# A sequential scan over ranks of neighbours: all 25 tiles in one rank instead of five groups of five

### What is the reference?

```python
def mobius_add(x, y):
    x2 = jnp.sum(x * x, axis=-1, keepdims=True)
    y2 = jnp.sum(y * y, axis=-1, keepdims=True)
    xy = jnp.sum(x * y, axis=-1, keepdims=True)
    num = (1.0 + 2.0 * xy + y2) * x + (1.0 - x2) * y
    den = 1.0 + 2.0 * xy + x2 * y2
    return num / jnp.maximum(den, EPS)
...
    messages = mobius_add(x[src], -x[dst])
    def body(out, em):
        m, idx = em
        return (out.at[idx].set(mobius_add(out[idx], m)), None)
    total, _ = jax.lax.scan(body, out0, (messages, dst))
...
    agg = jax.ops.segment_sum(edge_attr, receivers, num_segments=x.shape[0])   # fourth layer
```

### What does the change do?

The scan goes over all 25 tiles for each rank. Since the nodes are sorted, the groups run out of edges one after the other; `phases` loops over the turns that all five groups share, then over those that only the first four, three, two or one have, and then over the turns of the first tile alone. Each rank's row buffer holds 25 tiles, the slot lists are loaded in two halves of two ranks for each group, the product with the node's own row has one buffer instead of two, and `us` is gone: ScalarE scales `O` in place. VectorE's product for the next rank is issued behind the product with the running sum. Between ScalarE and VectorE the work of a rank is handed over in pieces of five tiles. The attribute sums take one tile per rank, are kept in seven PSUM banks, and are copied out at the end of the stage.

```diff
+                        s.link(dve.tensor_tensor(ctl[:, TB:TB + NGRP], ctl[:, FB + 1:FB + 1 + NGRP], ctl[:, FB:FB + NGRP],
+                                                 ALU.subtract))
+                        s.link(dve.tensor_tensor(ctl[:, PB:PB + NGRP - 1], ctl[:, FB + NGRP:FB + NGRP + 1]
+                                                 .to_broadcast([1, NGRP - 1]), ctl[:, FB + 1:FB + NGRP], ALU.subtract))
...
-                rows, slot, slots_in, rows_in, rows_free, marker = pass_memory(c2, MW)
-                prod = [sb(f"dot_prod{i}", [P, G, D], F32, c2) for i in range(2)]
-                us = sb("us", [P, G, D], F32, c2)
+                rows = [sb(f"rank_rows{q}", [P, NTILE, MW], F32, c2) for q in range(RB)]
+                slot = [sb(f"half_slots{h}", [P, NGRP, 2 * G], I32, c2) for h in range(2)]
...
+                prod = sb("dot_prod", [P, NTILE, D], F32, c2)
...
+                def phases(eng, body, before_lone=None):
+
+
+                    fb = bounds(eng, FB, NGRP + 1, [0, *range(1, NGRP + 1)], unit_hi)
+                    lone = bounds(eng, LONE, 1, [1], [unit_hi[1]])[0]
+                    turns = bounds(eng, TB, NGRP, [1] * NGRP, [unit_hi[g + 1] - unit_hi[g] for g in range(NGRP)])
+                    over = [None, *bounds(eng, PB, NGRP - 1, [NGRP - m for m in range(1, NGRP)],
+                                          [unit_hi[NGRP]] * (NGRP - 1))]
+                    top = NLIST - 1
+
+                    def where(w):
+                        return lambda g, more: nc.s_assert_within(w + fb[g] + lone + more if g else w + more, 0, top)
+
+                    def phase(m, lo, hi):
+                        with eng.Fori(lo, hi) as w:
+                            before = m * w + over[m] if m < NGRP else m * w
+                            body(m, m * G, w, before, before, where(w))
+
+                    phase(NGRP, 0, turns[NGRP - 1])
+                    for m in range(NGRP - 1, 0, -1):
+                        with eng.If(turns[m] < turns[m - 1]):
+                            phase(m, turns[m], turns[m - 1])
+                    if before_lone:
+                        before_lone(turns[0])
+                    with eng.Fori(0, lone) as v:
+                        body(1, 1, turns[0] + v, None, fb[NGRP] + v, where(turns[0] + v), v, fb[NGRP])
+                    return fb[NGRP] + lone
...
+                        def attr(t, q):
+                            for m in range(QT):
+                                at = sp.value_load(block_at[0:1, bass.ds(QT * t + m, 1)], min_val=0, max_val=E - ROOM)
+                                sp.wait_ge(added, QT * t + m + 2)
+                                sp.sem_inc(marker, 1)
+                                sp.dma_start(attr_rows[:, m], edge_attr[bass.ds(at, ROOM)].rearrange("(c p) d -> p c d", p=P)
+                                             ).then_inc(attr_in[m], 16)
+
+                        def load(h, g, at):
+                            sp.dma_start(slot[h][:, g, :], slot_node[bass.ds(at, 1), :, 2 * G * h:2 * G * (h + 1)]
+                                         .rearrange("o p k -> (o p) k")).then_inc(slots_in[h], 16)
+
+                        def body(m, n, u, before, _, at, v=None, base=None):
+                            for q in range(RB):
+                                sp.wait_ge(rows_in[q], (16 * G) * before + 16 * n if v is None
+                                           else (16 * G) * base + 16 * v + 16)
+                                sp.sem_inc(marker, 1)
+                                if q % 2:
+                                    for g in range(m):
+                                        load(q // 2, g, at(g, 1))
+                                if v is None:
+                                    with sp.If(u < HOT_UNITS):
+                                        attr(tile_of(u, q), q)
...
+                        def body(m, n, u, _, before, at, v=None, base=None):
+                            for q in range(RB):
+                                if q % 2 == 0:
+                                    pool.wait_ge(slots_in[q // 2], 16 * before + 16 * NGRP)
+                                pool.wait_ge(rows_free[q], u + 1)
+                                pool.sem_inc(marker, 1)
+                                for k in range(n):
+                                    at_k = (q % 2) * G + k % G
+                                    pool.indirect_dma_start(
+                                        rows[q][:, k, :], None, m_tab,
+                                        bass.IndirectOffsetOnAxis(ap=slot[q // 2][:, k // G, at_k:at_k + 1], axis=0)
+                                    ).then_inc(rows_in[q], 16)
+
+                        phases(pool, body)
...
+                        def body(m, n, u, _, before, at, v=None, base=None):
+                            def pieces(count, q, done, op):
+                                for g in range(m):
+                                    if count is not None:
+                                        act.wait_ge(count, (RB * NGRP) * u + (NGRP * q + g + 1))
+                                    for k in range(g * G, min(n, (g + 1) * G)):
+                                        a = op(k)
+                                    a.then_inc(done, 1 if g + 1 < m else NGRP - g)
+
+                            def dot_sums(q):
+                                pieces(prod_in, q, dotted,
+                                       lambda k: act.activation(prod[:, k, :], prod[:, k, :], ACT.Copy,
+                                                                accum_out=sdd[q % 2][:, 1, k:k + 1]))
+
+                            dot_sums(0)
                             for q in range(RB):
+                                if q + 1 < RB:
+                                    dot_sums(q + 1)
                                 act.wait_ge(scale_in, u * RB + (q + 1))
-                                for k in range(n):
-                                    a = act.activation(us[:, k, :], O[:, g * G + k, :], ACT.Copy,
-                                                       scale=ab[:, 0, k:k + 1])
-                                a.then_inc(scaled, 1)
-                                if q + 2 < RB:
-                                    dot_sums(g, u, n, q + 2)
-                                elif g:
-                                    dot_sums(g, u + 1, n, q + 2 - RB)
-
-                        sweep(act, body, before=widen)
-                        take(NGRP - 1)
-                        act.wait_ge(summed, NGRP)
+                                pieces(None, q, scaled,
+                                       lambda k: act.activation(O[:, k, :], O[:, k, :], ACT.Copy, scale=ab[:, 0, k:k + 1]))
+                                if v is None:
+                                    with act.If(u < HOT_UNITS):
+                                        widen(tile_of(u, q), q)
+
+                        phases(act, body, rest_of_attr(act, widen))
...
+                            def dots(q):
+                                dve.wait_ge(rows_in[q], (16 * G) * before + 16 * n if v is None
+                                            else (16 * G) * base + 16 * v + 16)
+                                for g in range(m):
+                                    if q == 1:
+                                        dve.wait_ge(dotted, (RB * NGRP) * u + (g + 1))
+                                    k = slice(g * G, min(n, (g + 1) * G))
+                                    TT(prod[:, k, :], rows[q][:, k, 0:D], X[:, k, :],
+                                       ALU.mult).then_inc(prod_in, 1 if g + 1 < m else NGRP - g)
...
+                            def against_sum(q):
+                                return s.go(TT(junk[:, 0:n, :], rows[q][:, 0:n, 0:D], O[:, 0:n, :], ALU.mult))
...
+                                t = s.go(dve.tensor_reduce(sums[:, 1, 0:n], junk[:, 0:n, :], AX.X, ALU.add))
+                                if q == 0:
+                                    for _ in message(0):
+                                        pass
...
+                                    dve.wait_ge(scaled, (RB * NGRP) * u + (NGRP * q + g + 1))
+                                    for k in range(g * G, min(n, (g + 1) * G)):
+                                        t = s.go(STT(out=O[:, k, :], in0=R[:, k, 0:D], scalar=bab[:, 0, k:k + 1],
+                                                     in1=O[:, k, :], op0=ALU.mult, op1=ALU.add))
+                                        next(side, None)
...
+                            dots(0)
+                            for q in range(RB):
+                                t = against_sum(q)
+                                if q + 1 < RB:
+                                    dots(q + 1)
+                                add_message(q, t, message(q + 1) if q + 1 < RB else iter(()))
```

(174 more changed lines are left out.)

144 lines of the change are left out of this document (99 added, 45 removed).

### Where does the old version spend its time?

One profiled execution on the slowest core, in us unless ns is written; L12 is line 12 of the kernel. 1 busy time (PEld: TensorE's weight loads), 2 busy tenths in 40 slices (PEclk: granted clock), 3 DMA queues, 4 the chain that ended last, 5 costly groups with the idle time before them and its releaser, 6 DMA issues. The chain is left out here.

```text
span 2770.1 us, 28985 instructions
## 1 busy us (share of the span) xinstructions
PE 821.7 (30%) x4761; PEld 488.7 (18%) x4761; DVE 1968.6 (71%) x8504; ACT 621.6 (22%) x2101; POOL 1257.8 (45%) x1371
## 2 busy tenths in 40 slices
PE   1204888799820200020202020050002231313234
PEld 0101333355510200020202020030001120111114
DVE  7856888754532688899898988854566665766575
ACT  1321222200000333244444444101111111111102
POOL 2030111142025664366565655037757757676703
PEclk9855888899965555555656565585556565666567
DMA  1001111153522522423436354033445545565720
GB/s 38 0 1 34 72 72 72 60 181 135 194 54 35 139 43 34 97 67 71 114 44 139 59 125 40 24 135 102 121 97 149 167 141 137 135 175 150 135 65 26
DMA packets 220101, 254.84 MB, mean 92 GB/s; under 512 B 93937, under 2 KB 179256, under 8 KB 219980
## 3 DMA queue, kind: packets, MB, share of 16 engines
q0 software_dynamic: 46128, 86.06, 16.3%
q1 hardware_dynamic: 148284, 128.16, 15.9%
q10 hardware_dynamic: 25568, 39.33, 3.8%
HBM read 181.45 MB, written 72.01 MB: 91 GB/s over the span
## 5 line engine op out<-in xcount | busy, mean ns | idle before, releaser
L1206 POOL DMA_INDIRECT rows<-m_tab,slot x502 | 490.5, 977 | 349.9 <-issue 247.8
L1206 POOL DMA_INDIRECT pair<-t_tab,slot x492 | 503.7, 1024 | 238.2 <-issue 142.6
L700 PE MATMUL sum_ps<-split,adj 128*128 128x384 bf16 x1875 | 344.4, 349 | 22.7 <-DVEq L711 12.1
L1228 PE MATMUL acc<-wrow,ident 128*128 128x512 f32 x192 | 142.3, 834 | 621.9 <-DVEq L2162 621.9
L1305 PE MATMUL acc<-attr_rows,hot 128*32 128x128 f32 x1000 | 82.1, 298 | 659.8 <-issue 382.8
L1341 ACT ACTIVATE us<-O,ab 128x128 f32<-128x128 f32 x492 | 155.7, 390 | 406.4 <-DVEq L1454 406.4
L700 PEld LDWEIGHTS sum_ps<-split,adj 128*128 128x128 bf16 x1875 | 195.6, 105 | 168.6 <-issue 61.6
L1305 PEld LDWEIGHTS acc<-attr_rows,hot 128*32 128x32 f32 x1000 | 77.2, 120 | 664.6 <-issue 660.9
L935 DVE TENSOR_SCALAR key_hot<-iota_k,edge_col 128x275 bf16<-128x275 f16 x600 | 181.4, 302 | 0.0
L1316 ACT ACTIVATE dot_prod<-dot_prod 128x128 f32<-128x128 f32 x532 | 157.1, 296 | 88.5 <-DVE dot_prod L1373 88.5
L2097 DVE COPY small<-pair 128x40 f32<-128x40 f32 (+1 forms) x54 | 10.9, 202 | 224.0 <-DMA pair<-t_tab,slot 217.7
(11 more groups left out here) (364 smaller groups left out, 2652.6 us busy)
## 6 DMA issues: line engine op xcount, KB each, us to landing
adj<-adj_tab SPq DMA_DIRECT2D x42, 800.0 KB, 4.3
attr_rows<-in_edge_attr_dram SPq DMA_DIRECT2D x100, 320.0 KB
kept_rows<-keep ACTq DMA_DIRECT2D x50, 640.0 KB
kept<-kept_rows SPq DMA_DIRECT2D x48, 640.0 KB, 4.3
adj_tab<-adj SPq DMA_DIRECT2D x25, 800.0 KB, 3.5
rows<-m_tab,slot POOLq DMA_INDIRECT x502
pair<-t_tab,slot POOLq DMA_INDIRECT x492, 2.8
kept_scores<-small ACTq DMA_DIRECT2D x50, 40.0 KB
```

Of the source, the lines that this page charges most:

```text
L700: mm = pe.matmul(out, lhs[:, h, :], split[:, h].rearrange("p a d -> p (a d)"), start=h == 0, stop=h == NTILE - 1)
L1206: pool.indirect_dma_start(rows[q][:, k, :], None, table, bass.IndirectOffsetOnAxis(ap=slot[q][:, k:k + 1], axis=0)).then_inc(rows_in[q], 16)
L1228: pe.matmul(acc[:, 0:4 * P].rearrange("p (k d) -> p k d", k=4), ident[:], rows[:, 0:4, 0:D], start=start, stop=False, skip_group_check=True)
```

### What were the times without the change?

| | us |
|---|---|
| median of 3 runs | 2768.66 (2765.91 to 2773.2) |
| the profiled execution's own time | 2771.94 |
| its span in the trace | 2770.1 |
| scan stage in the trace | 899 to 1735 |
| VectorE busy in the whole span | 1968.6 (71%) |
| GpSimd busy in the whole span | 1257.8 (45%) |
| ScalarE busy in the whole span | 621.6 (22%) |

### Faster or slower?

Change in run time: -2.2%.

| | before | after |
|---|---|---|
| median of 4 runs | 2768.71 us (2765.91 to 2773.2) | 2705.85 us (2703.2 to 2712.57) |
| ratio | | 0.9775, 95% interval 0.9752 to 0.9798 |
| span of the profiled execution | 2770.1 | 2710.7 |
| scan, first gather to the last update | 899.9 to 1729 | 903.4 to 1665 |

The kernel is 63 us faster; 124 us were forecast, and the time lies above the range. The scan itself went from 829 to 762 us.

A forecast was written before the change was run, and what follows sets the result against it. GpSimd's gathers were to replace VectorE as the scan's limit: 623 us, plus 15 attribute loads, 10 last rank, 54 one-tile ranks, 10 loops and eviction, gives 712 against 836, 124 less. Predicted 2645 us, range 2615 to 2690.

The forecast's parts named there:

- 22 to 24 us of VectorE: Scan, 25-tile rank: VectorE's two products and sum 3.5 + 3.8 + 3.5 us, updates 7.3, small operations 4 to 5.
- strongest counter-case: Scan: single product buffer and ScalarE's work serial with VectorE, near 45 us a wide rank, kernel 2813 us; slower: 0.04.
- 1.25 us from one gather to the next: Scan, GpSimd: gathers start 1.25 us apart, so a 25-tile rank has 25 x 1.25 + 0.9 = 32 us of them.
- 15 us for attribute loads beside the gathers: Scan: some 15 us added to the 623 us of gathers for attribute loads running beside them.
- 0.9 us at the border of each rank: Scan, GpSimd: 0.9 us more between gathers at a rank's border, counted in the 32 us of a 25-tile rank.
- forecast at 530 us: Scan, 16 wide ranks: 515 us of gathers, with some 15 us for attribute loads beside them.
- 79 for the gathers of the 15-tile turn: Scan, the one turn of four ranks over 15 tiles: 79 us, with GpSimd's gathers as the limit.
- 29 for those of the 5-tile turn: Scan, the one turn of four ranks over 5 tiles: 29 us, with GpSimd's gathers as the limit.
- 10 for the last rank: Scan: 10 us for the last rank, added to the gathers' 623 us.
- 54 for the one-tile ranks: End of the scan: 12 one-tile ranks at 4.5 us, 54 us in all.
- 10 for loops and eviction: Scan stage: about 10 us for more loops, branches and the eviction of seven banks at the end.
- the 712: Scan stage: forecast total of 712 us against 836 before, about 124 us less, with nothing behind the stage moving.

### Why the prediction named the new limit and forecast twice the gain

**The main cause of the measured outcome.** The scan over all 25 tiles is faster because 36 rounds of small VectorE operations replace 108, and it gains only a part of that because GpSimd's gathers take over as the limit. VectorE's small operations covered 393 us of the scan before and 143 after. Before, 25 tiles took VectorE five ranks of 7.35 us, 36.7, and more in the first group and at the borders between groups. After, the gathers of one 25-tile ("wide") rank take 34.7 us, and the scan became 67 us shorter, 829 to 762. With three of every five gathers left out, and VectorE's and ScalarE's instructions in the wide ranks unchanged, a wide rank took 23.4 us and the kernel 2503.74 us in one run: that is about what the new order of work would give if the rows were there.

**Right: VectorE's share and the change of the limit.** The prediction gave a wide rank 22 to 24 us of VectorE, and 23.4 were measured with fewer gathers. It named the gathers as the new limit, and VectorE's waits for their rows rose from 23.7 to 238.5 us. Its strongest counter-case, one serial chain of VectorE and ScalarE at 45 us a rank, isn't there: 23.4 us is all that the two need. Putting the next rank's product behind the update of the running sum instead of behind the product with it, in the wide ranks, left the kernel at 2702.76 us against 2705.85: within noise.

**Wrong: a gather's pace was taken as fixed.** The prediction took 1.25 us from one gather to the next out of a stretch where VectorE's longest product was 0.82 us. The change made that product one of five times as many elements, 3.49 us. A gather that begins under it doesn't end until it is over: 3.59 us in most cases instead of 0.94, once under each of the 16 wide products. Over the 16 ranks the gathers took 55.6 us more than 400 x 1.25; about 39 of it is these long gathers, the rest smaller delays (1.0 to 1.6 us a gather) beside the other products and the updates. Cutting the long product into five pieces, with nothing else changed, took 31 us out of the wide ranks and brought the kernel to 2673.19 us; making the other product long as well brought it to 2741.51 us. The trace of the kernel before already had the sign of it, gathers of 977 ns in the mean with a shortest of 938 and a longest of 1592:

```profile
L1206 POOL DMA_INDIRECT rows<-m_tab,slot x502: 938/944/1592, 899.9 to 1720.7; - x168
```

The Trainium skill, "SBUF — State Buffer", section "Who interferes with whom", says that the ports which VectorE and GpSimd share are an exclusive lock, that a VectorE instruction with two SBUF inputs contends with a GpSimd instruction that reads SBUF, and that `tensor_reduce` on trn2 never contends. By that rule the trace agrees: the gather takes its row numbers from a tile in SBUF and stood behind the product, and those beside the 3.48 us sum took 0.95 us. The same section tells of a probe in which `tensor_tensor` did not stall a DMA; for these gathers the measurement decides, 3.59 us against 0.94. The Trainium skill, "GPSIMD Engine Reference", section "Specifications", names the same two-input case. That shared ports are what holds the gather up was not tested by itself; the runs show which VectorE instruction does it, and for how long.

**Wrong in the same sum, and partly cancelling.** 15 us for attribute loads beside the gathers: with a fifth of each load the 16 ranks shrank by 1.6 us, so they cost next to nothing. 0.9 us at the border of each rank: in the kernel after, the first gather of every wide rank starts 0.3 us after the one before it ends, like any other, so these 14 us did not occur. Together the wide ranks were forecast at 530 us and took 555.6. It was luck that the miss is no larger: these two terms, 29 us, hid half of the gathers' 55.6.

**Wrong: the narrow ranks.** From the end of the wide gathers to the end of the scan the forecast was 182 us (79 for the gathers of the 15-tile turn, 29 for those of the 5-tile turn, 10 for the last rank, 54 for the one-tile ranks, 10 for loops and eviction), and it took 206.6. The trace parts them so: 90.5 us until the last rows of the 15-tile turn are used, which is 83 of gathers and 7.5 until they have landed; 26.2 for VectorE to finish the rank before it and that one; 33.8 for the 5-tile turn; 56.1 for twelve one-tile ranks, 4.7 each. The largest miss is in the middle: 60 us where 39 were forecast (29 and 10). There the limit goes back to VectorE and ScalarE, and the forecast went on adding gathers. With three of every five gathers left out the ranks of the 5-tile turn followed each other no faster, 9.6, 7.7 and 7.1 us apart in both traces. In the waits of the kernel after (engine and line, what it waited for: us in total, times, longest) GpSimd stands in the narrow ranks until VectorE frees a buffer, and twice until slot lists land:

```profile
POOL rank_rows L1365 <- DVEq L1553: 46.0, 10, 7.4
POOL rank_rows L1365 <- DMA half_slots<-slot_node: 15.9, 2, 8.2
```

How much of the 206.6 us another hand-over at the narrow ranks would save wasn't tried.

**The errors side by side.** The scan was forecast at 712 us and took 762.2: 25.6 us more in the wide ranks and 24.6 in the narrow ones. Another 6.6 us come from what the 712 was set against: the 836 us of the stage before hold 0.9 us ahead of the first gather and 5.7 behind the scan, which the sum has no term for. What lies behind the scan was 4.3 us longer (1045.1 against 1040.8 from the copy of the sums to the end). 1.5 of that is the wait for the end of the stage, where seven banks are now copied out; the rest is less than this part varies by without a change to it, 1037.2 to 1043.4 in the five experiments. The first gather came 3.5 us later than before, and in four of the experiments it lay between 897 and 902 us, so that isn't shown to be an effect of the change either.

Two readings of the prediction were off without a part in its sum: 7.8 us is a rank at the border of a turn and not the steady state, 7.35, and 25 scalings at 0.31 us are 7.8 us and not 7.6.

### What carries over to other kernels?

When a change takes work off the engine that sets the pace, find the next limit, and then ask whether the change alters that limit's own pace too: a duration read beside short instructions need not hold beside long ones. Where GpSimd gathers set the pace and VectorE multiplies two SBUF tensors beside them, one long product can cost more than the same product in pieces; here five pieces cost VectorE 0.3 us and saved GpSimd 2 us in every rank. At the end of a pipelined stage add the work of the engine that will be the last there, not the pace of the one that was the limit until then.

### What did the runs show of the hardware?

- A gather of 128 rows of 528 bytes: 0.94 us of GpSimd's time, and 1.25 us from start to start, the same with 57 or 85 GB/s moving through the DMA engines.
- The same gather begun under a 3.5 us VectorE product of two SBUF tensors: it ended 0.8 us after the product in all 16 cases of the changed kernel, up to 3.84 us long; beside a sum of the same size with one input, 0.94 or 0.95 us. With both products in one piece, two gathers that began within 0.03 us of a product's start got through in 0.94 us. With the products in pieces of 0.8 us no gather was above 1.6 us.
- VectorE wasn't delayed by the gathers in turn: the 128 x 3200 product took 3.48 or 3.49 us in every one of the 16 wide ranks.
